# Values token by token, projections and attention as one flow, tables turned later

## The chip, the core and the metric

The program runs on one core of a Trainium2 chip. The metric is the device time of one execution, in microseconds. Five engines run their own in-order instruction streams and meet only at semaphores: TensorE (PE; its weight loads are shown as PEld), VectorE (DVE), ScalarE (ACT), GpSimd (POOL) and SyncE (SP), which issues all the transfers here.

## What is computed

Four sequences (B = 4) of 1024 tokens of width 128, all in f32. The first layer is a linear attention, the second a product-key expert layer:

```python
Q = layer_norm(x @ Wq + bq, ...); K = layer_norm(x @ Wk + bk, ...); V = layer_norm(x @ Wv + bv, lnv_g, lnv_b)
phiQ, phiK = tanh(Q @ Wphi_q + bphi_q) + 1, tanh(K @ Wphi_k + bphi_k) + 1
alpha = softmax(mean(Q) . K / sqrt(D)) * Lq          # one weight for each key and head, and a zero key ahead
attn = (phiQ @ (phiK * alpha).T @ V) / (phiQ @ sum(phiK * alpha) + EPS)
attn = layer_norm(attn + gamma * conv(attn), ...)    # grouped convolution of 5 taps along the tokens
x = layernorm(x + attn + mlp(attn) + x)              # MLP of 512
sim = (rmsnorm(x) @ wq.T) . keys                     # then the top 16 of 32 x 32 in each of 8 heads
out = layernorm(x + sum over the chosen experts of gelu(xn . table_down) * softmax(score) * table_up)
```

## The kernel before

Activations lie with the 128 features on the partitions, 4096 tokens along the free dimension, in chunks of 512 (one PSUM bank, eight banks in all). The stages follow one another; two waits of all four engines for one another (`fence`) stand among them: behind setup, and behind the projections.

*Setup.* SP loads x and all weights in a fixed order (L315 to L331). TensorE turns the four samples (`turn_x`), the vectors, the keys and the table `down` by products with the identity (L552 to L564); ScalarE copies them out of PSUM; eight products make `keymat`, the query weights times the keys (L568 to L571), and five expand the convolution's taps (L573). VectorE centres the square weights and W2 and makes constants such as `sel` (L1091 to L1123). Then `fence` 1. `LOOP_ALIGN` (L67, L1085) puts that many increments of an otherwise unused semaphore ahead of VectorE's code.

*Projections* (L579 on TensorE, L885 on ScalarE, L1129 on VectorE): a loop over the four samples. For the two chunks of each sample and for values, queries and keys: a product over 512 columns, Square on ScalarE, a mean over the features by a product with `mean_m`, Ln and Exp for the inverse root, and two VectorE operations that normalise and apply gain and bias (L1138, L1143). The values are then turned back to token rows on TensorE (L594) and copied (L900) to `vrow`. Then `fence` 2.

*Attention* (L598, L905, L1150): a loop over two pairs of samples. Scores of the keys, their maximum (L1160), Exp (L908), tanh of the key features (L912), their product (L1166), tanh of the query features (L917), turning the weighed keys (L620), copying them out (L920), keys by values (L627), sums of the keys (L1177) and the two block-diagonal matrices `ksm` and `kvm`. Then for each sample denominators and numerators (L641), Ln and Exp of the denominator (L928, L930) and three VectorE operations that divide (L1194, L1196, L1199). POOL splits the result into two parts of lower precision (`split_att`, L405, L407).

*Behind it*, all untouched but for the tables: the convolution (L653 to L655), the MLP (L671 to L682), variances of its output (L689), Ln and Exp of them (L962 to L967), the normalised rows `x2T` and `xnT` (L1246, L1248), the first score products (`scores`, from rows that SP copies out of `xnT`), then two groups of 16 tiles of 128 tokens: first the hidden values of all 1024 experts (`hidden_blocks`, L696, with GELU at L976 and L982), then `tile` by `tile` the choice and weighing of experts, in loops of two tiles on every engine.

## Time and profile before

| | us |
|---|---|
| median of 3 runs (846.33 to 852.02) | 847.01 |
| the profiled execution | 848.89 |
| its span | 847.1 |
| busy in the span: TensorE, ScalarE, VectorE, POOL | 791.3, 692.1, 640.1, 380.2 |

The profiled execution is one run with a recorder; the span goes from its first to its last instruction. Busy times are sums over the whole span, so they hide that the stages have different limits. Line numbers are those of the kernel before. L535 and L538 are the helpers that issue most products and all the turns, so the stage must be read from the time, not from the line. Each f32 product shows as two passes.

### The profile page before, as it was taken

Reading aid. Unit: us, or ns where it says so; the run is one execution under the profiler, and the core shown is the slowest. Engines: PE = TensorE matmul, PEld = TensorE weight load, DVE = VectorE, ACT = ScalarE, POOL = GpSimd, SP = SyncE. Lnnn points to the kernel's source line nnn. Section 1 sums busy time; section 2 is a strip of 40 time slices with the busy share of each in tenths; the row PEclk is TensorE's granted clock in tenths of the full one; section 3 lists DMA queues with packets and bytes.
Section 4 is the critical chain, followed back from the end, with each engine's and each line's share of the span. In section 5 each row is a group of like instructions: output and inputs, shape, how many; then the busy total and the mean of one; then the engine's idle time right before and its main releaser. Section 6 shows DMA issues by size and latency. Waiting matters only on the chain.

```text
span 847.1 us, 18975 instructions
## 1 busy us (share of the span) xinstructions
PE 791.3 (93%) x4515; PEld 609.6 (72%) x4515; DVE 640.1 (76%) x3413; ACT 692.1 (82%) x1207; POOL 380.2 (45%) x449
## 2 busy tenths in 40 slices
PE   5896889989969799999999999998999999999997
PEld 4332454756638688888888888776888888888886
DVE  3357556782177699999999999705999999999982
ACT  3787444455488899999999999788999999999996
POOL 0100004505333456565655657533565656556552
PEclk9999899999989999999999999999999999999999
DMA  8000000000000000000000000000000000000000
GB/s 222 1 0 0 0 1 0 0 1 0 0 9 8 7 5 17 10 9 19 9 9 12 16 9 11 20 4 7 5 18 10 9 19 9 9 13 15 6 8 14
DMA packets 23192, 11.43 MB, mean 13 GB/s; under 512 B 2396, under 2 KB 23024, under 8 KB 23152
## 3 DMA queue, kind: packets, MB, share of 16 engines
q1 hardware_dynamic: 23152, 10.98, 4.7%
q8 instruction: 15, 0.25, 0.1%
q14 instruction: 25, 0.20, 0.1%
HBM read 4.68 MB, written 2.10 MB: 8 GB/s over the span
## 4 chain that ended last, share of the span: by engine, by line
PE 82%; ACT 7%; DVE 5%; issue 3%; DMA 1%; SPq 1%; POOL 0%; DVEq 0%; ACTq 0%; POOLq 0%
PE ps L538 26%; PE ps L535 14%; PE ps L728 11%; PE ps L734 9%; PE ps L770 7%; PE ps L679 3%; PE ps L696 2%; PE ps L698 2%; PE ps L697 2%; ACT arena L892 1%; ACT arena L896 1%; PE ps L653 1%; PE ps L654 1%; PE ps L655 1%; DVE arena L1138 1%
## 5 line engine op out<-in xcount | busy, mean ns | idle before, releaser
L538 PE MATMUL ps<-ident,arena 128*128 128x128 f32 x1933 | 294.7, 275 | 9.6 <-DMA arena<-in_x 9.3
L538 PEld LDWEIGHTS ps<-ident,arena 128*128 128x128 f32 x1933 | 243.0, 142 | 51.5 <-issue 8.4
L1006 ACT ACTIVATE arena<-ps,arena 128x512 f32<-128x512 f32 x384 | 276.3, 720 | 1.2 <-PE ps L734 1.1
L999 ACT ACTIVATE arena<-ps,arena 128x512 bf16<-128x512 f32 x384 | 273.9, 714 | 2.0 <-PE ps L728 1.2
L728 PE MATMUL ps<-sel,att_lo 128*128 128x512 f32 x384 | 191.8, 500 | 1.1 <-ACT arena L1006 0.7
L469 POOL TENSOR_TENSOR arena<-arena 128x512 f32<-128x512 f32 x128 | 131.7, 1051 | 105.2 <-DVE arena L1293 100.4
L734 PE MATMUL ps<-arena,neg_ident 128*128 128x512 bf16 x384 | 146.8, 382 | 7.7 <-ACT arena L999 7.7
L1361 DVE SCALAR_TENSOR_TENSOR arena<-ps,arena 128x512 f32<-128x512 f32 x128 | 95.7, 748 | 47.3 <-PE ps L535 46.9
L478 POOL TENSOR_TENSOR arena<-arena 128x512 f32<-128x512 f32 x64 | 81.9, 1279 | 103.4 <-DVE arena L1361 103.3
L728 PEld LDWEIGHTS ps<-sel,att_lo 128*128 128x128 f32 x384 | 73.2, 191 | 19.3 <-ACT arena L1006 13.1
L770 PEld LDWEIGHTS ps<-up,arena 128*128 128x128 f32 x512 | 76.1, 191 | 8.3 <-DVE arena L1368 2.0
L770 PE MATMUL ps<-up,arena 128*128 128x128 f32 x512 | 76.9, 275 | 1.6 <-DVE arena L1368 1.6
L535 PE MATMUL ps<-sel,att_lo 128*128 128x512 f32 x128 | 72.4, 566 | 0.0
L1272 DVE MAX8 arena<-arena 128x8 f32<-128x32 f32 x512 | 63.0, 178 | 0.3 <-issue 0.2
L405 POOL CAST att_hi<-arena 128x1028 fp32r<-128x1028 f32 x4 | 4.2, 1040 | 116.5 <-DVE arena L1199 104.6
L1368 DVE TENSOR_TENSOR arena<-ps,arena 128x512 f32<-128x512 f32 x64 | 43.7, 683 | 14.7 <-PE ps L538 14.4
L1306 DVE MATCH_REPLACE8 arena<-arena 128x66 f32<-128x66 f32 x256 | 50.8, 212 | 0.0
L734 PEld LDWEIGHTS ps<-arena,neg_ident 128*128 128x128 bf16 x384 | 37.6, 98 | 14.5 <-ACT arena L999 7.2
L535 PE MATMUL ps<-keymat,arena 128*128 128x256 f32 x128 | 41.5, 410 | 6.5 <-DMA arena<-xnT 3.9
L1354 DVE CAST att_lo<-ps 128x512 fp32r<-128x512 f32 x64 | 43.9, 686 | 3.2
L535 PE MATMUL ps<-arena,wsq 128*128 x80 | 39.8, 632 | 5.6 <-DVE arena L1143 3.6
L448 POOL TENSOR_TENSOR att_hi<-arena,att_hi 128x512 fp32r<-128x512 f32 x32 | 41.0, 1282 | 2.6
(183 smaller groups left out, 1381.8 us busy)
## 6 DMA issues: line engine op xcount, KB each, us to landing
arena<-in_x SPq DMA_DIRECT2D x4, 512.0 KB, 6.5
arena<-xnT SPq DMA_DIRECT2D x32, 64.0 KB, 1.8
arena<-x2T SPq DMA_DIRECT2D x32, 64.0 KB, 1.9
out<-arena SPq DMA_DIRECT2D x32, 64.0 KB, 1.6
arena<-in_table_down SPq DMA_DIRECT2D x1, 512.0 KB
arena<-in_ffn_wq SPq DMA_DIRECT2D x1, 512.0 KB, 7.4
w<-in_W SPq DMA_DIRECT2D x2, 256.0 KB, 5.3
up<-in_table_up SPq DMA_DIRECT2D x1, 512.0 KB, 6.0
```

Source lines behind the costliest of these rows:

```text
L469: g.tensor_tensor(wgt[k].rearrange("p (i j) -> p i j", j=KEYS), euv[:, d, 0, hf * HI:(hf + 1) * HI].unsqueeze(2).broadcast_to([P, HI, KEYS ...
L478: g.tensor_tensor(wgt[hf * ND], wgt[hf * ND], wgt[hf * ND + 1], ALU.add).then_inc(S["d_sum"], 1)
L535: return mm(dst, lhsT, rhs, start=True, stop=True)
L538: return mm(dst, src, idn, is_transpose=True, start=start, stop=stop, skip_group_check=True)
L728: mm(ps[:, n % RING, :], splitT[q][:, h, :], sel[:, hf * HALF:(hf + 1) * HALF], start=True, stop=False, skip_group_check=True).then_inc(S[ ...
L734: mm(ps[:, n % RING, :], neg_ident[:, :], pen[n % 2], start=False, stop=True, skip_group_check=True).then_inc(S["a_acc"], 1)
L770: mm(ps[:, 7, 0:P], ztT[q][:, n, :], up[:, n, :], start=(n == 0), stop=False, skip_group_check=True)
L999: f(pen[n % 2], ps[:, n % RING, :], ACT.Relu, bias=cutb[q][:, h:h + 1], scale=-BIG).then_inc(S["a_pen"], 1)
L1006: f(mexp[n % 2], ps[:, n % RING, :], ACT.Exp, bias=nbias[q][:, h:h + 1]).then_inc(S["a_exp"], 1)
L1272: ins = v.max(top[q][:, h, s, 0:8], sim[q][:, h, s, :])
L1306: heads(lambda h: v.match_replace(out=cand2[:, h, :], in_to_replace=best[:, h, 0:8], in_values=cand[:, h, :], imm_value=LOWEST))
L1361: v.scalar_tensor_tensor(out=wgt[k], in0=ps[:, 4, :], scalar=tau[q][:, h:h + 1], in1=wgt[k], op0=ALU.is_ge, op1=ALU.mult).then_inc(S["d_cu ...
```

## The change

Values are computed token by token: the sample's turned chunk is the stationary operand and the centred weights the moving one, so that the result has tokens on the partitions and needs no turning back. Its variance is a sum of squares along the free dimension (VectorE), and one scale for each token. The value bias comes in as a product of ones with a row; gain and bias of the value normalisation are applied later to the small product of keys by values (`weighted_values`).

Queries and keys are handled 1024 columns at a time in one work buffer each (`square`, `scale_of`, `normal`). Both `fence`s go. Each engine runs the four samples as straight code in an order of its own, with semaphores of each buffer; the turns of the next sample stand between the products of this one, and half of the copies of x move to VectorE. Attention is rewritten as functions of one sample, called in an interleaved order, with fixed banks (`S_BANK`, `F_BANK`).

The loads of the keys, of `down` and of the query weights move behind `split_att` on SP, into the buffer that held the attention rows; their turning, `keymat` and the split of `down` move behind the MLP. VectorE's constants for later stages move into sample 0 (`later_setup`: seven short ones and `sel`), the taps' expansion into sample 1 (`conv_setup`), the centring of W2 into sample 2 (`w2_setup`). The operations in `greatest`, `weigh_keys`, `key_sums`, `add_one` are those of L1160 to L1180, `weighted_values` has two short operations more than L1184, and the division is as before with semaphores of its own.

```diff
-LOOP_ALIGN = 48
...
+LOOP_ALIGN = 35
...
+            sp.dma_start(vrows, a["vectors"]).then_inc(S["vec_in"], 16)
+            sp.dma_start(wsq[:, :, :], a["squares"].rearrange("n e f -> e n f")).then_inc(S["sq_in"], 16)
+            sp.dma_start(gamma1[:, :], a["gamma"]).then_inc(S["gamma_in"], 16)
             load_x(1)
...
+            sp.wait_ge(S["att_lo_ok"], B)
+            sp.wait_ge(S["table_room"], 2)
+            sp.dma_start(down, a["table_down"][0:NEXP, :].rearrange("(b r) d -> r b d", r=P)).then_inc(S["down_in"], 16)
+            sp.dma_start(wq_sb, a["ffn_wq"].rearrange("(n r) d -> r n d", r=P)).then_inc(S["wq_in"], 16)
+            for s in range(2):
+                sp.dma_start(kpad[64 * s:64 * s + 64, :, 64 * s:64 * s + 64], keys[s]).then_inc(S["keys_in"], 16)
...
-            fence(pool, 1)
+            pool.wait_ge(S["taps_ok"], 1)
             split_weights(taps, taps_hi, taps_lo)
+            pool.sem_inc(S["taps_split"], 1)
             pool.wait_ge(S["late_in"], 16 * 3)
             split_weights(w1, w1_hi, w1_lo)
-            fence(pool, 2)
+            pool.sem_inc(S["w1_split"], 1)
...
+            g.memset(kpad[0:64, :, 64:128], 0.0).then_inc(S["table_room"], 1)
...
+            g.memset(kpad[64:128, :, 0:64], 0.0).then_inc(S["table_room"], 1)
...
+            def turn_x(b, h, bank):
...
                 pe.wait_ge(S[f"x_in{b}"], 16)
-                need(pe, S["xT_done"], b - 1)
+                for n in range(4):
+                    ins = turn(ps[:, bank, n * P:(n + 1) * P], xin[b][:, 4 * h + n, :], ident[:, :])
+                ins.then_inc(S["x_turned"], 1)
...
+            def v_values(i, p):
+                c = i * 2 + p
+                x_ready(i, p)
+                mm(ps[:, V_BANK + p, :], ones_r, bias_r, start=True, stop=False, skip_group_check=True)
+                for n in range(4):
+                    ins = mm(ps[:, V_BANK + p, n * P:(n + 1) * P], xT[:, c * CH + n * P:c * CH + (n + 1) * P],
+                             wvqk[:, 0, :], start=False, stop=(n == 3), skip_group_check=True)
+                ins.then_inc(S["yv_full"], 1)
...
+            for i in range(B):
+                last = i == B - 1
+                if not i:
+                    pe.wait_ge(S["w_ok"], 1)
+                need(pe, S["q_free"], i)
+                for p in range(2):
+                    x_ready(i, p)
+                    one(ps[:, Q_BANK + p, :], wvqk[:, 1, :], chunk(xT, i * 2 + p)).then_inc(S["yq_full"], 1)
...
+                v_values(i, 0)
...
+                need(pe, S["v_done"], 2 * i)
+                if last:
+                    pe.wait_ge(S["wexp_ok"], 1)
+                    pe.wait_ge(S["gain_ok"], 1)
+                    tap_columns(V_BANK + 1, range(4), 0)
+                else:
+                    turn_x(i + 1, 1, V_BANK + 1)
+                pe.wait_ge(S["qsq_done"], i + 1)
+                need(pe, S["kln_ok"], i)
...
+                for p in range(2):
+                    one(ps[:, VAR_BANK + p, :], mean_m[:, :], qwork[:, p * CH:(p + 1) * CH]).then_inc(S["qvar_full"], 1)
+                need(pe, S["k_free"], i)
+                for p in range(2):
+                    one(ps[:, K_BANK + p, :], wvqk[:, 2, :], chunk(xT, i * 2 + p)).then_inc(S["yk_full"], 1)
...
+                if last:
+                    pe.wait_ge(S["taps_out"], 1)
+                else:
+                    x_ready(i + 1, 1)
+                v_values(i, 1)
+                pe.wait_ge(S["v_done"], 2 * i + 1)
+                if last:
+                    tap_columns(V_BANK, range(4, TAPS), 4)
+                else:
+                    turn_x(i + 1, 0, V_BANK)
+                pe.wait_ge(S["ksq_done"], i + 1)
+                pe.wait_ge(S["qln_ok"], i + 1)
+                for p in range(2):
+                    one(ps[:, VAR_BANK + p, :], mean_m[:, :], kwork[:, p * CH:(p + 1) * CH]).then_inc(S["kvar_full"], 1)
...
+            scores_of_keys(0)
+            features_of_keys(0)
+            scores_of_keys(1)
+            features_of_queries(0)
+            features_of_keys(1)
+            for b in range(2):
+                turn_keys(b)
+                scores_of_keys(b + 2)
+                keys_by_values(b)
+                features_of_queries(b + 1)
+                features_of_keys(b + 2)
+            turn_keys(2)
+            features_of_queries(3)
+            keys_by_values(2)
+            turn_keys(3)
+            denominators(0)
+            keys_by_values(3)
+            numerators(0)
+            for b in range(1, B):
+                denominators(b)
+                numerators(b)
+            pe.wait_ge(S["den_used"], 3)
+            pe.wait_ge(S["taps_split"], 1)
...
+            for c in range(CHUNKS - 2):
+                u_variance(c)
+            pe.wait_ge(S["keys_in"], 32)
+            pe.wait_ge(S["var_in"], 1)
+            for j in range(4):
+                ins = turn(ps[:, 2, j * P:(j + 1) * P], kpad[:, j, :], ident[:, :])
+            ins.then_inc(S["keys_turned"], 1)
+            pe.wait_ge(S["u_done"], 2 + CHUNKS)
+            for c in range(CHUNKS - 2, CHUNKS):
+                u_variance(c)
+            pe.wait_ge(S["down_in"], 16)
+            pe.wait_ge(S["var_in"], 2)
+            for n in range(EB):
+                ins = turn(ps[:, 4 + n // 4, (n % 4) * P:(n % 4 + 1) * P], down[:, n, :], ident[:, :])
+            ins.then_inc(S["down_turned"], 1)
+            pe.wait_ge(S["wq_in"], 16)
+            pe.wait_ge(S["keyT_ok"], 1)
+            for s in range(2):
+                for j in range(4):
+                    dst = ps[:, 3, :].rearrange("p (h s k) -> p h s k", h=FH, s=2)[:, 2 * j:2 * j + 2, s, :]
+                    ins = one(dst, wq_sb[:, s * 4 + j, :], keyT[:, j, :, :, s])
+            ins.then_inc(S["keymat_full"], 1)
             pe.wait_ge(S["var_in"], PAIRS4)
+            pe.wait_ge(S["keymat_ok"], 1)
...
+                    pe.wait_ge(S["down_ok"], 1)
...
+            def row_scale(c):
+                act.wait_ge(S["vsum_ok"], c + 1)
+                cols = slice(4 * c, 4 * c + 4)
+                f(vrs[:, cols], vsum[:, cols], ACT.Ln, bias=LN_EPS, scale=1.0 / E).then_inc(S["vln_ok"], 1)
+                act.wait_ge(S["vln_ok"], c + 1)
+                f(vrs[:, cols], vrs[:, cols], ACT.Exp, scale=-0.5).then_inc(S["vrs_ok"], 1)
+            def v_square(c):
+                act.wait_ge(S["yv_full"], c + 1)
+                need(act, S["vsum_ok"], c - 1)
+                f(vsq[c % 2], ps[:, V_BANK + c % 2, :], ACT.Square).then_inc(S["vsq_done"], 1)
+            def square(bank, j, i, buf, full, free, done):
+                act.wait_ge(S[full], 2 * i + 2)
+                need(act, S[free], i)
+                f(buf, two(bank), ACT.Square, bias=cbias[:, j:j + 1]).then_inc(S[done], 1)
+            def scale_of(i, buf, full, ln, done):
+                act.wait_ge(S[full], 2 * i + 2)
+                f(buf, two(VAR_BANK), ACT.Ln, bias=LN_EPS).then_inc(S[ln], 1)
+                act.wait_ge(S[ln], i + 1)
+                f(buf, buf, ACT.Exp, scale=-0.5).then_inc(S[done], 1)
+            def last_scales(i):
+                row_scale(2 * i + 1)
+                scale_of(i, kwork, "kvar_full", "kln_ok", "krs_ok")
+            for i in range(B):
+                if i:
+                    last_scales(i - 1)
+                square(Q_BANK, 1, i, qwork, "yq_full", "qn_ok", "qsq_done")
+                v_square(2 * i)
+                row_scale(2 * i)
+                scale_of(i, qwork, "qvar_full", "qln_ok", "qrs_ok")
+                square(K_BANK, 2, i, kwork, "yk_full", "kn_ok", "ksq_done")
+                v_square(2 * i + 1)
+                if i + 1 < B:
+                    x_out(i + 1, 0, V_BANK)
+                else:
+                    act.wait_ge(S["taps_full"], 2)
+                    f(taps[:, 4, :], ps[:, V_BANK, 0:P], ACT.Identity).then_inc(S["taps_out"], 1)
+            last_scales(B - 1)
...
+            weights_of_keys(0)
+            tanh_of_keys(0)
+            weights_of_keys(1)
+            tanh_of_queries(0)
+            tanh_of_keys(1)
+            for b in range(2):
+                turned_keys_out(b)
+                weights_of_keys(b + 2)
+                tanh_of_queries(b + 1)
+                tanh_of_keys(b + 2)
+            turned_keys_out(2)
+            tanh_of_queries(3)
             act.preload_act_table_set("natural_log_exp_and_others")
+            turned_keys_out(3)
             for b in range(B):
...
+                inverse(b)
...
+            def v_out(c):
+                dve.wait_ge(S["vrs_ok"], c + 1)
+                v.tensor_tensor(chunk(vrow, c).rearrange("p (n e) -> p n e", e=E),
+                                ps[:, V_BANK + c % 2, :].rearrange("p (n e) -> p n e", e=E),
+                                vrs[:, 4 * c:4 * c + 4].unsqueeze(2).broadcast_to([P, 4, P]),
+                                ALU.mult).then_inc(S["v_done"], 1)
...
+            def normal(i, bank, j, name, buf, dst, ready, free, ok):
+                dve.wait_ge(S[ready], i + 1)
+                v.scalar_tensor_tensor(out=buf, in0=two(bank), scalar=cbias[:, j:j + 1], in1=buf,
+                                       op0=ALU.add, op1=ALU.mult).then_inc(S[free], 1)
+                dve.wait_ge(S[free], i + 1)
+                v.tensor_scalar(dst[:, i * L:(i + 1) * L], buf, vc(name + "_g"), vc(name + "_b"), ALU.mult,
+                                ALU.add).then_inc(S[ok], 1)
...
+            for i in range(B):
+                if i:
+                    v_out(2 * i - 1)
+                    normal_k(i - 1)
+                if i + 1 < B:
+                    dve.wait_ge(S["x_turned"], X_ORDER.index((i + 1, 1)) + 1)
+                    v.tensor_copy(chunk(xT, i * 2 + 3), ps[:, V_BANK + 1, :]).then_inc(S["xT_done"], 1)
+                else:
+                    dve.wait_ge(S["taps_full"], 1)
+                    v.tensor_copy(taps[:, 0:4, :].rearrange("p k e -> p (k e)"), ps[:, V_BANK + 1, :]).then_inc(S["taps_out"], 1)
+                v_sum(2 * i)
+                if i == 0:
+                    later_setup()
+                if i == 1:
+                    conv_setup()
+                v_out(2 * i)
+                normal(i, Q_BANK, 1, "lnq", qwork, qn, "qrs_ok", "q_free", "qn_ok")
+                v_sum(2 * i + 1)
+                dve.wait_ge(S["qn_ok"], i + 1)
+                do(v.tensor_reduce(qsum[:, i:i + 1], qn[:, i * L:(i + 1) * L], AX.X, ALU.add))
+                v.scalar_tensor_tensor(out=qmat[i], in0=group_m[:, :], scalar=1.0 / (L * float(HD) ** 0.5),
+                                       in1=qsum[:, i:i + 1].broadcast_to([P, P]), op0=ALU.mult,
+                                       op1=ALU.mult).then_inc(S["qmat_ok"], 1)
+                if i == 2:
+                    w2_setup()
+            v_out(2 * B - 1)
...
+            dve.wait_ge(S["rows_in"], 32)
+            greatest(0)
+            normal_k(B - 1)
+            dve.wait_ge(S["taps_out"], 2)
+            v.tensor_tensor(taps[:, PAD, :], taps[:, PAD, :], centre[:, :], ALU.add).then_inc(S["taps_ok"], 1)
+            dve.wait_ge(S["phi0_act"], 1)
+            do(v.tensor_scalar(phi0[:, :], phi0[:, :], 1.0, None, ALU.add))
+            greatest(1)
+            for b in range(2):
+                weigh_keys(b)
+                key_sums(b)
+                add_one(b)
+                greatest(b + 2)
+                weighted_values(b)
+            weigh_keys(2)
+            key_sums(2)
+            add_one(2)
+            weigh_keys(3)
+            weighted_values(2)
+            key_sums(3)
+            add_one(3)
+            weighted_values(3)
...
+            dve.wait_ge(S["keys_turned"], 1)
+            v.tensor_copy(keyT.rearrange("p j a k h -> p (j a k h)"), ps[:, 2, :]).then_inc(S["keyT_ok"], 1)
...
+                if j == 0:
+                    dve.wait_ge(S["keymat_full"], 1)
+                    v.tensor_copy(keymat[:, :], ps[:, 3, :]).then_inc(S["keymat_ok"], 1)
                 if j + 3 < PAIRS4:
                     var_in(j + 3)
+                if j == 1:
+                    dve.wait_ge(S["down_turned"], 1)
+                    hi = down_hi[:, :, :].rearrange("p n e -> p (n e)")
+                    v.tensor_copy(hi, two(4)).then_inc(S["down_hi_ok"], 1)
+                    dve.wait_ge(S["down_hi_ok"], 1)
+                    v.tensor_tensor(down_lo[:, :, :].rearrange("p n e -> p (n e)"), two(4), hi.bitcast(F32),
+                                    ALU.subtract).then_inc(S["down_ok"], 1)
```

## Rows read from the trace of the kernel before

**Rows 1.** Stretches: us; busy PE, PEld, DVE, ACT, POOL (count); clock, DMA, GB/s.

```profile
0.00:24.30 24.30, 12.51 (x75) 11.16 (x76) 8.44 (x25) 8.79 (x15) 2.27 (x14) 1.00 0.73 193
24.30:86.40 62.10, 51.41 (x128) 20.18 (x128) 34.67 (x54) 47.16 (x82) 3.82 (x4) 0.95 0.00 0
52.40:66.20 13.80, 12.61 (x32) 4.84 (x32) 8.54 (x14) 11.32 (x21) 0.00 (x0) 1.00 0.00 0
86.40:126.90 40.50, 36.29 (x149) 21.35 (x150) 22.86 (x46) 18.97 (x26) 0.00 (x0) 0.95 0.00 1
235.00:254.00 19.00, 12.75 (x31) 7.36 (x29) 15.38 (x12) 17.84 (x19) 6.61 (x5) 0.82 0.04 10
279.00:530.00 251.00, 247.57 (x1675) 209.56 (x1676) 233.41 (x1517) 237.83 (x439) 150.26 (x184) 0.99 0.04 11
```

**Rows 2.** Timeline of setup: start, us, engine and line, operation, idle before.

```profile
4.68 1.94 PE L538 MATMUL ps<-ident,arena 128*128 128x128 f32 x8 [4.68 <-DMA arena<-in_x]
...
24.30 7.11 PE L535 MATMUL ps<-arena,wsq 128*128 x12 [2.02 <-DVEq L294]
```

**Rows 3.** Chain that ended last, end of attention: start, us, what.

```profile
134.91 1.03 ACT arena L928
...
135.97 1.07 ACT arena L930
...
138.32 1.25 DVE arena L1196
...
141.16 0.49 PE ps L653
...
141.65 0.23 PE ps L654
...
148.41 0.86 PE ps L535 x2
```

**Rows 4.** Groups of one projection round: busy us, mean ns, idle before.

```profile
L888 ACT ACTIVATE arena<-ps,cbias 128x512 f32<-128x512 f32 x6 | 4.1, 687 | 2.0 <-PE ps L535 2.0
...
L1143 DVE TENSOR_SCALAR arena<-arena,vcol 128x512 f32 x4 | 2.2, 546 | 0.6 <-DVE arena L1138 0.5
...
L538 PE MATMUL ps<-ident,arena 128*128 128x128 f32 x8 | 1.0, 272 | 0.0
```

**Rows 5.** The same view of the attention stage.

```profile
L627 PE MATMUL ps<-arena 128*128 x64 | 7.7, 278 | 2.9 <-ACT arena L920 2.9
...
L917 ACT ACTIVATE arena<-ps,vcol 128x1024 f32 x4 | 4.5, 1114 | 4.3 <-PE ps L535 4.3
...
L1172 DVE TENSOR_SCALAR arena<-arena x4 | 2.8, 690 | 0.8 <-ACT arena L917 0.8
...
L909 ACT ACTIVATE arena<-arena 128x1 f32<-128x1 f32 x4 | 0.8, 192 | 0.0
```

**Rows 6.** The same view of setup.

```profile
L1097 DVE TENSOR_TENSOR sel<-selxy 128x1024 fp32r<-128x1024 f32 x1 | 1.2, 1225 | 0.0
```

**Rows 7.** The page's costliest groups: a copy from PSUM.

```profile
L1354 DVE CAST att_lo<-ps 128x512 fp32r<-128x512 f32 x64 | 43.9, 686 | 3.2
```

**Rows 8.** The same view of two stretches around the second barrier.

```profile
80.00:86.40 6.40, 0.00 (x0) 0.00 (x0) 5.19 (x9) 2.10 (x4) 0.00 (x0) 0.78 0.00 0
86.40:90.20 3.80, 3.75 (x5) 1.69 (x6) 0.00 (x0) 0.38 (x1) 0.00 (x0) 0.50 0.01 2
```

**Rows 9.** Timeline behind the MLP.

```profile
240.62 1.21 DVE L1246 TENSOR_TENSOR x2T<-arena 128x1024 f32<-128x1024 f32 x1
...
247.70 2.21 DVE L1246 TENSOR_TENSOR x2T<-arena 128x1024 f32<-128x1024 f32 x1
...
255.50 2.06 ACT L976 ACTIVATE arena<-ps 128x512 f32<-128x512 f32 x4
```

**Rows 10.** The page's DMA queues and issues.

```profile
q14 instruction: 25, 0.20, 0.1%
...
arena<-xnT SPq DMA_DIRECT2D x32, 64.0 KB, 1.8
```

545 lines of the change are left out of this document (257 added, 288 removed).

## The prediction

> **What bounds the kernel now.** I read the busy times by stage first [rows 1]. The reader is to see two kinds of stage. From 279 us on TensorE is busy 247.6 of 251 us; the experts' tiles are bound by TensorE and the change doesn't touch them. The first three stages are the opposite: in 0 to 24.3 us TensorE works 12.5 us, in 24.3 to 86.4 us 51.4 of 62.1, in 86.4 to 126.9 us 36.3 of 40.5, and no other engine is full either. They are bound by waits. Then the chain that ended last, around the end of attention [rows 3]: Ln, Exp and three VectorE passes stand one behind the other for one batch, and the convolution's first product starts at 141.16. From there the chain is TensorE products in a row, 0.23 us each in single-pass form, up to the end of the MLP. So the quantity to forecast is one: when does the convolution start? Everything behind it moves along, apart from what the tables add near 235 us.
>
> **What the change removes, adds and moves.** All times below are of this one execution. Unit prices: a f32 product over 512 columns is two passes, 0.86 us [rows 3]. ScalarE over 1024 columns: Ln 1.03, Exp 1.06 [rows 3], with a bias operand 1.11 [rows 5]; over 512, 0.69 [rows 4]; a 1-column pass 0.19 [rows 5]. VectorE: a product over 1024 columns 1.25 [rows 3], from PSUM too, a copy of 512 from PSUM 0.69 [rows 7]; sums and scaled copies of 512 columns, and those of W2, I take at the same 0.69. A gain-and-bias pass over 512 took 0.55 [rows 4]; over 1024 the trace has only one with a constant, 0.69 [rows 5], so it lies between 0.69 and 1.10, and I take 0.8, nearer the second form's fixed part spread over twice the columns. A dependent VectorE step adds 0.15 (four waits of L1143 for L1138 are 0.5 to 0.6 [rows 4]); a hop between two operations showed 0.03 from L928's end to L930 [rows 3], and I take 0.05.
>
> *Setup.* Before, the first projection waits at 24.3 for a barrier of all engines, behind every table [rows 2]. After, it needs sample 0 turned (TensorE starts on it at 4.68 and takes 1.94 [rows 2]), the vectors turned and copied, and the square weights, 0.33 MB queued right behind sample 0: at the 193 GB/s of this stage [rows 1] 1.7 us, landed near 6.4. Centring them is three VectorE operations, about 1.45 us: 7.9. The vectors run alongside: turned at 6.9, three copies of 0.19 behind two of ScalarE's chunk copies, then two small products: 8.5. I take **8.5** for the first query product, 8.0 to 11.5 as ends (the late one if the squares land only behind sample 1).
>
> *A round of projections.* A round before takes 13.8 us, with TensorE busy 12.6, ScalarE 11.3 and VectorE 8.5 of it; the window 52.4 to 66.2 is one of three alike [rows 1]. TensorE after: eight 0.86 products (queries, keys and the two variances), two value chunks of four 128-column products at 0.24 (64 passes in 7.7 us [rows 5]) plus one bias product of 0.23, and eight turns of 0.13 (1.0 us for eight [rows 4]): 6.9 + 2.4 + 1.0 = 10.3. ScalarE: two squares 2.2, two of half the width 1.4, Ln and Exp twice 4.2, a copy 0.6, four tiny passes 0.8: 9.2. VectorE: two normalisings 4.1, five passes over 512 3.5, the query sum over 1024 and its spread 1.5: 9.1. None comes near 13.8, so the round is set by a loop of waits. Following the two in-order programs, ScalarE and VectorE hand work to and fro: normalising the last keys 1.25 + 0.15 + 0.8 = 2.2, the copy of the next half sample 0.69, the value sum 0.69, the row scale (two tiny passes) 0.45, Ln and Exp of the queries 2.1, normalising the queries 2.2, value sum 0.69, row scale 0.45, Ln and Exp of the keys 2.1: 11.6, with ten hops of 0.05 **12.05**. The ends are 10.3 (TensorE alone) and 13.8 (no better than now).
>
> Round 0 has no keys ahead of it, but carries the later constants on VectorE, 2.6 us of which 1.2 is `sel` [rows 6]. Its chain: 8.5, query product 1.7, values 1.2, square 0.7, copy and sum 1.3, constants 2.6, values out 0.7, normalising 2.2, sum and scale 1.15, Ln and Exp 2.1: 22.2. To that I add 1.2 for half clock, 23.4: after 6.4 us without work TensorE ran at 0.50 for its next 3.8 us [rows 8], and the first dense stretch here has sparse work ahead of it as well. The convolution's expansion in round 1 falls into a wait of VectorE (ScalarE is still in Ln and Exp of the queries) and costs nothing; without that cover it is 1.5. Centring W2 (two passes of 0.69, a tiny one and gaps, 1.7) sits ahead of the values and keys of round 2 and has no cover: 1.7. So the last Exp ends at 23.4 + 3 x 12.05 + 1.7 = 61.2, and TensorE is done with the last variance 2.7 before that, at **58.5**.
>
> *Attention.* Before, 86.4 to 141.16, two pairs behind a barrier. After, per batch TensorE does the turn 1.04, scores, query and key features 1.72 each and keys by values 1.92: 8.1. VectorE: 22.9 us for four batches now [rows 1], 5.7 each, and two more short operations on the gain and bias, about 6.9 with gaps. ScalarE 19.0 for four [rows 1], 4.7 each. So TensorE sets the pace if order allows it: twelve double products 20.6, four turns 4.2, four keys by values 7.7, and eight double products of numerators and denominators 13.8, together 46.2. Walking the order with the prices above leaves 1.0 us idle, at the first keys' weighing, and slacks of about 0.6 us elsewhere. The fourth division ends 52.4 behind the start, but the convolution's first two outputs need it only after 7 us of their own products. Start of the convolution: 58.5 + 47.2 = **105.7**, 35.5 earlier than 141.2. If the 0.6 slacks are too small, four rounds lose about 1 us each.
>
> POOL's splits of taps and W1 now fall into this stage. A VectorE product took 1.21 us by itself and 2.21 with POOL beside it [rows 9]. At most that is one microsecond on each of the two operations that POOL's 4 us can meet, 2 us; while POOL split the attention rows, L1196 with its two SBUF inputs took 1.25 [rows 3], so nothing is the lower end, and I take nothing, as that row is of this stage and the weighing of keys is its like. The Trainium skill's GPSIMD Engine Reference (Key points) says that POOL and VectorE share SBUF interfaces and contend when VectorE has two SBUF inputs; the slowed product has two. By that rule the attention stage would be up to 2 us longer.
>
> *The tables.* Turning the keys, the down table and the key matrix moves from setup into the stage behind the MLP, where ScalarE is busy 17.8 of 19.0 us with Ln and Exp, VectorE 15.4 and TensorE 12.8 [rows 1]. The loads are queued on SP behind the attention rows, 100 us ahead of their use, ahead of nothing that SP must send sooner. POOL fills the padding of the keys behind its last split, two short fills ahead of the MLP's first split, which waits for ScalarE anyway. VectorE gets four more operations: 0.69 + 0.69 + 1.25 + 1.25 with a wait of 0.7 for the key products and 0.15 between the last two, 4.7 us; about 2.6 of it fits into the 3.6 that VectorE was free there. The last normalised rows, which the first GELU waits for at 255.50 [rows 9], come 2.1 later. The first expert blocks wait for the split down table, to about 252.3, but the second scores held them at 254.2 anyway. **+2.0**; between 1 (only TensorE's part counts) and 4 (no cover).
>
> *Sum.* 848.9 (span 847.1 and 1.8 around it) - 35.5 + 2.0 = 815.4. The profiled execution lies 1.9 above the median of 847.0, so **813.5** for the median.
>
> **The rivals.** *TensorE becomes the bound in the rounds*: the ping-pong hides behind its 10.3 us. For it: its share is already 51.4 of 62.1 [rows 1]. Against it: the loop of waits is longer than 10.3 by four whole operations. Three rounds of 1.75 less: 808.
>
> *The waits take the old round's place*: each engine works in order, and one value sum in front of Ln and Exp holds ScalarE for 2 us a round; a little more of it gives 13.8. Three rounds of 1.75, four attention rounds of 1 and tables at 4: 825.
>
> *The experts' loops fetch code again.* Code lengths ahead of VectorE's loops change, and `LOOP_ALIGN` with them. Now the code fetches are few, 25 packets on the queue with the most of them [rows 10]. Two fetches a turn at about 1.8 us, the landing of a small transfer [rows 10], less the 2.2 us of VectorE that are free in two tiles (17.6 idle in the 16 tiles of 279 to 530 [rows 1]), cost 1.4 in each of 12 turns: 830. The Trainium skill's Runtime: NRT & Kernel Launch (Instruction fetch mechanics) says that a taken branch to code no longer resident waits for a fetch; by it the loops are the place to look.
>
> *The other side: TensorE's clock.* The flow makes TensorE's work sparser in the rounds, 10.3 in 12. Were it held at 0.50 as in [rows 8] through rounds and attention, 87 us of work would double, 900. It ends slower than now from 67 us at half clock on, where the loss passes 33.5. Against it: 51.4 busy of 62.1 with shorter gaps kept the clock mostly full.
>
> *The change does not do what it says*: a wait at the convolution on the taps' or W1's split holds the start. VectorE hands the taps over near 65, and POOL has 4 us of work on both, so they are ready 35 us before. It would take a loss of 25 to come within 1%: 838.5.
>
> **How the numbers follow.** Forecast 0.67, own range 806 to 821 (start 8.0 to 11.5, one slack, tables 1 to 4). TensorE bound 0.08, old round 0.15, loops 0.05, clock 0.02, no effect 0.03. The range to hold 8 in 10 goes from 803 to 829, taking in the bounds of rounds and attention. A change within 1%, 838.5 to 855.5, is about what a measurement of this kernel can't tell from none. Faster by more: 0.94; within: 0.04; slower: 0.02.
>
> **What would show it.** First query product at 8.5 (over 12 refutes the setup step); rounds of 12.05 with ScalarE idle ahead of the first row scale; TensorE near full from 58.5 to 105.7, the convolution's start there; first GELU of the experts 2 us later behind the MLP's end than now; and the same time for two tiles. I am wrong most likely where a small dependent operation sits in the ping-pong that I priced by a hop of 0.05, or where the first rounds stay at half clock for longer.

## The result and the profile after

| | before | after |
|---|---|---|
| median, us | 849.51 (4 runs, 846.33 to 852.19) | 812.88 (4 runs, 811.98 to 814.41) |
| the profiled execution | 848.89 | 813.57 |
| its span | 847.1 | 811.7 |

The ratio is 0.9576, with a 95% interval of 0.9550 to 0.9602. The stretches of the new kernel, in the columns of [rows 1]:

```profile
0.00:8.72 8.72, 3.62 (x16) 2.86 (x16) 2.06 (x7) 3.08 (x8) 1.48 (x12) 1.00 0.76 212
8.72:20.00 11.28, 11.28 (x26) 5.80 (x25) 5.18 (x13) 3.69 (x6) 0.00 (x0) 1.00 0.60 159
31.00:42.00 11.00, 11.00 (x43) 5.90 (x42) 9.02 (x12) 8.25 (x14) 0.00 (x0) 1.00 0.00 0
66.50:102.33 35.83, 35.32 (x154) 21.05 (x153) 30.27 (x55) 21.72 (x25) 5.61 (x4) 1.00 0.00 1
198.00:221.00 23.00, 17.28 (x66) 11.75 (x65) 20.89 (x34) 20.39 (x23) 8.82 (x7) 0.78 0.03 9
241.00:495.00 254.00, 248.69 (x1658) 211.16 (x1689) 235.02 (x1526) 240.41 (x443) 150.82 (x184) 0.99 0.04 11
495.00:541.00 46.00, 40.60 (x216) 33.51 (x216) 15.41 (x95) 35.12 (x60) 16.18 (x20) 0.96 0.04 11
```

The first query product comes at 8.72 instead of 24.30 [rows 2]. TensorE, which had idled 11 of 62 us in the projections and 4 of 40 in attention [rows 1], is now busy in all of a round (11.00 of 11.00, of which turns_twice below shows 0.3 to be room) and in 35.32 of 35.83 us of attention. The chain that ended last, around the end of attention (start, us, what), answers to [rows 3]:

```profile
95.05 1.03 ACT arena L1078
...
96.11 1.06 ACT arena L1080
...
97.20 1.24 DVE arena L1420
...
98.46 2.56 DVE arena L1423
...
101.05 1.24 DVE arena L1427
...
102.33 1.98 PE ps L554 x4
104.31 0.23 PE ps L753
...
111.30 0.86 PE ps L554 x2
```

The division chain is still there, here for the second sample, but it stands beside TensorE's last products. The variance product of the first convolution output, at 148.41 before, is now at 111.30. In the timeline of TensorE the first convolution product starts at 103.75, against 141.16.

Where the span changed, from mark to mark in both traces: up to the convolution's first product 141.16 to 103.75, **-37.41**; convolution and MLP, up to the first variance product behind the MLP, 92.97 to 92.67, -0.30; from there to the end of the first stage of hidden values 43.31 to 44.02, **+0.71**; the first group's tiles 274.75 to 275.07, +0.32; the second stage of hidden values 23.25 to 24.55, **+1.30**; the rest 271.66 to 271.64. Together -35.40, which is 811.7 - 847.1. Of the 37.41, 15.58 lie ahead of the first query product (24.30 to 8.72), 13.08 between it and the first scores of the keys (62.15 to 49.07) and 8.75 from there to the convolution (54.71 to 45.96). No run takes back the move of the tables out of setup, or the values token by token, by itself, so what each of these gives alone is not shown.

### The profile page after: what moved, and what is told of

Read it like the earlier page. It is cut to its first block, busy times and chain, and to the rows that moved or that the text cites. A ratio compares the mean times of both kernels' runs of the same rounds, so it can differ in the third digit from the quotient of the medians.

```text
span 811.7 us, 18593 instructions
## 1 busy us (share of the span) xinstructions
PE 775.6 (96%) x4461; PEld 609.0 (75%) x4525; DVE 648.2 (80%) x3415; ACT 673.9 (83%) x1173; POOL 380.9 (47%) x450
## 4 chain that ended last, share of the span: by engine, by line
PE 82%; DVE 10%; ACT 4%; issue 3%; POOL 1%; DMA 0%; DVEq 0%; POOLq 0%; ACTq 0%
PE ps L557 27%; PE ps L554 13%; PE ps L852 12%; PE ps L858 8%; PE ps L894 7%; PE ps L781 3%; PE ps L820 2%; PE ps L822 2%; PE ps L821 2%; DVE arena L1319 1%; PE ps L697 1%; PE ps L774 1%; PE ps L775 1%; PE ps L773 1%; ACT arena L1167 1%
## 5 line engine op out<-in xcount | busy, mean ns | idle before, releaser
L557 PE MATMUL ps<-ident,arena 128*128 128x128 f32 x1901 | 289.8, 274 | 5.1 <-DMA arena<-in_x 4.7
L557 PEld LDWEIGHTS ps<-ident,arena 128*128 128x128 f32 x1901 | 238.4, 141 | 44.6 <-issue 7.6
L1601 DVE SCALAR_TENSOR_TENSOR arena<-ps,arena 128x512 f32<-128x512 f32 x128 | 95.8, 749 | 49.0 <-PE ps L554 47.2
L858 PE MATMUL ps<-arena,neg_ident 128*128 128x512 bf16 x320 | 122.4, 383 | 1.6 <-ACT arena L1167 1.6
L1517 DVE MATCH_REPLACE8 arena<-arena 128x32 f32<-128x32 f32 x256 | 41.7, 176 | 0.0
L1150 ACT ACTIVATE arena<-ps 128x512 f32 x56 | 33.6, 600 | 6.4 <-PE ps L822 2.1
```

Source lines behind the costliest of these rows:

```text
L557: return mm(dst, src, idn, is_transpose=True, start=start, stop=stop, skip_group_check=True)
L858: mm(ps[:, n % RING, :], neg_ident[:, :], pen[n % 2], start=False, stop=True, skip_group_check=True).then_inc(S["a_acc"], 1)
L1601: v.scalar_tensor_tensor(out=wgt[k], in0=ps[:, 4, :], scalar=tau[q][:, h:h + 1], in1=wgt[k], op0=ALU.is_ge, op1=ALU.mult).then_inc(S["d_cu ...
```

## The experiments

Each run changes one thing in the new kernel unless it says otherwise. Executions of one kernel differ by up to 9 us: the new kernel, run again beside the last experiment (control), gave a median of 816.05 (6 runs, 811.47 to 817.51), a ratio of 0.9609 [0.9575, 0.9643]. So effects of 1 us are read from distances between marks in the profiled executions, and medians serve for the larger ones. In kernels that leave the stage alone, the way to the convolution repeats within 0.3 us and the way to the first GELU within 0.05. The stage's end varies from 44.01 to 44.71, and convolution and MLP, whose products no run changes, from 92.67 to 94.92, so these two show less. The marks: the end of the last Exp of the keys for sample 0 and for sample 3; from the latter to the convolution's first product; from the first variance product behind the MLP to the first GELU and to the end of the first stage of hidden values; the length of the second such stage.

| run | keys 0 | keys 3 | to convolution | to GELU | to stage's end | second stage | median | ratio to before |
|---|---|---|---|---|---|---|---|---|
| before | | | | 21.37 | 43.31 | 23.25 | 849.51 | |
| after | 25.92 | 60.15 | 43.60 | 22.82 | 44.02 | 24.55 | 812.88 | 0.9576 [0.9550, 0.9602] |
| control | 23.27 | 57.49 | 43.59 | 22.81 | 44.03 | 24.58 | 816.05 | 0.9609 [0.9575, 0.9643] |
| warm | 22.92 | 57.14 | 43.59 | 22.81 | 44.67 | 24.66 | 814.10 | 0.9577 [0.9511, 0.9643] |
| turns_twice | 27.26 | 62.04 | 43.58 | 22.81 | 44.56 | 24.72 | 815.13 | 0.9590 [0.9533, 0.9647] |
| w2_late | 23.66 | 56.90 | 43.58 | 22.81 | 44.34 | 24.59 | 813.06 | 0.9580 [0.9530, 0.9629] |
| barrier | 23.85 | 58.08 | 49.43 | 22.81 | 44.52 | 24.66 | 818.73 | 0.9643 [0.9592, 0.9694] |
| barrier_filled | 23.24 | 57.46 | 47.76 | 22.82 | 44.08 | 26.09 | 817.83 | 0.9640 [0.9616, 0.9663] |
| w1_late | 23.28 | 57.50 | 43.66 | 22.79 | 44.01 | 24.60 | 811.57 | 0.9565 [0.9529, 0.9601] |
| pool_late | 23.59 | 57.82 | 43.44 | 22.81 | 44.24 | 24.61 | 813.78 | 0.9590 [0.9569, 0.9612] |
| no_tables | 23.24 | 57.46 | 43.72 | 21.36 | 43.31 | 23.21 | 810.85 | 0.9554 [0.9520, 0.9589] |
| align48 | 23.13 | 57.35 | 43.59 | 22.81 | 44.71 | 24.85 | 815.40 | 0.9602 [0.9557, 0.9646] |
| filled | 23.65 | 57.86 | 43.59 | 22.84 | 44.05 | 23.22 | 810.16 | 0.9557 [0.9516, 0.9598] |
| best | 23.06 | 56.30 | 43.67 | 22.83 | 44.07 | 23.22 | 807.01 | 0.9510 [0.9477, 0.9542] |

### The start: does TensorE's clock make the first round late? (warm, control)

```diff
+            def warm(n):
+                for _ in range(n):
+                    turn(ps[:, K_BANK, 0:P], ident[:, :], ident[:, :])
+            warm(12)                       # ahead of the first turn_x
...
+            warm(2)                        # ahead of the wait for centre_ok
```

> Change from the new kernel: 14 turns of the identity into a bank that is still free, 12 from the moment the identity is written (1.5 us) to the first tokens' arrival and 2 behind the setup's gamma product, so that TensorE has no idle before its first query product. Theory A (the first round is late because TensorE runs at the 1.2 GHz level until about 16 us, passes of 0.94 us instead of 0.45, and the round hands that on): the rise comes earlier, the last Exp of keys round 0 ends at 23.4 to 24.2 instead of 25.9, all that follows keeps its distance, time 810.4 to 811.2 against 812.9. Rival B (the first round is set by the setup on VectorE and ScalarE, or the rise doesn't depend on what TensorE did before): last Exp at 25.9 and 812.9, within 0.4.

> The new kernel once more, unchanged, for the comparison with the next. All theories: 812 to 814. Theory A (the moment at which TensorE first rises to 2.4 GHz differs from execution to execution, 12 to 17 us): the last Exp of keys round 0 ends somewhere from 23.2 to 27.3, the rounds after it stay at 11.1, 11.1, 12.05 and attention at 43.6 from the last keys to the convolution. Rival B (the late start of the profiled execution belongs to the kernel): 25.9 again.

TensorE's timeline at the start (start, us, engine and line, passes), first of the new kernel's first profiled execution, then of warm:

```profile
8.72 3.78 PE L554 MATMUL ps<-arena,wsq 128*128 128x512 f32 x4
...
13.15 2.08 PE L591 MATMUL ps<-wsq,arena 128*128 128x128 f32 x8
...
15.87 2.50 PE L554 MATMUL ps<-arena,mean_m 128*128 128x512 f32 x4
18.21 1.88 PE L554 MATMUL ps<-arena,wsq 128*128 128x512 f32 x4
```

```profile
8.56 3.14 PE L554 MATMUL ps<-arena,wsq 128*128 128x512 f32 x4
...
12.05 1.16 PE L598 MATMUL ps<-wsq,arena 128*128 128x128 f32 x8
...
13.49 1.89 PE L554 MATMUL ps<-arena,mean_m 128*128 128x512 f32 x4
```

Four passes take 1.88 us at 2.4 GHz and 3.78 at 1.2. In the first execution the lower level lasts into the products of 15.87, in warm only to within the first four. The keys of sample 0 end 3.0 earlier, with the rounds behind as long as they were: theory A for the mechanism. But control has no turns ahead and ends them at 23.27, so 25.92 was a late rise of that execution, not the kernel's. Of the 11 profiled executions of kernels without `warm`, nine end them between 23.1 and 23.9 and two at 25.9 and 27.3. What the turns give against the usual start is 0.2 to 0.9, and best, with the same turns, ends these keys at 23.06, so they are worth little. In warm's median, 814.10 where theory A had 810.4 to 811.2, nothing of it is left: its profiled execution has 94.84 instead of 92.67 us in convolution and MLP, where the granted clock is 0.57 in 140.25 to 148.15 and stays at 1.00 in the new kernel's first one. Control's median of 816.05 is above the 812 to 814 that was expected for all theories.

### The rounds: ping-pong or TensorE? (turns_twice, w2_late)

```diff
+                if b:                      # turns_twice: the same four turns once more
+                    for n in range(4):
+                        ins = turn(ps[:, bank, n * P:(n + 1) * P], xin[b][:, 4 * h + n, :], ident[:, :])
```

> Change from the new kernel: each of the six groups of four token turns in the rounds is done twice (same bank, same result), 0.44 us of TensorE each, 0.88 in each of rounds 0 to 2; nothing on the ping-pong between ScalarE and VectorE is longer. Theory A (ping-pong sets the round at 11.08; TensorE's own work by the distances between its starts is 10.8, so 0.3 is free): rounds of 11.6 to 11.7, time 814.2 to 814.9. Rival B (as the prediction sized it, TensorE needs 10.3, 0.8 is free): rounds 11.1 to 11.2, time 812.9 to 813.3. Rival C (TensorE alone sets the round, its busy time fills it): rounds 11.9 to 12.0, time 815.4 to 815.7.

```diff
-                if i == 2:                 # w2_late
-                    w2_setup()
...
+            w2_setup()                     # behind the fourth division
```

> Change from the new kernel: the three VectorE operations that centre W2 (1.54 us) are taken out of round 2 of the projections and put behind VectorE's last step of attention, where it waits for the convolution's first variance. Prediction's price: the centring costs 1.7 in the rounds, so the last Exp of keys ends at 58.4 instead of 60.15 and the time is 811.2. Theory A (round 3 takes 0.95 longer than the others, and that is the centring's price): 59.2 and 811.9. Rival B (round 3 is longer for TensorE's taps, the centring is covered): 60.1 and 812.9.

From keys to keys the new kernel's rounds are 11.08, 11.10 and 12.05, those of turns_twice 11.64, 11.66 and 11.48, and those of w2_late 11.08 three times. With w2_late the last round loses 0.97: theory A, the centring costs that and not 1.7. With 0.88 more for TensorE the two rounds that hold the extra turns grow by 0.57: TensorE then sets the pace (ScalarE's Ln at 48.45 waits 0.46 for its variance product), and its own work in a round is 11.65 - 0.88 = 10.77. The 1.3 to 2.0 in all that theory A expected was wrong: the three distances add 0.55, since only two of them hold the turns. In the third, the 0.57 that VectorE had gained covers that much of the centring (12.05 - 0.57 = 11.48). A stretch of the timeline of ScalarE and VectorE in the new kernel shows what sets 11.08 otherwise:

```profile
37.04 1.28 DVE L1319 SCALAR_TENSOR_TENSOR arena<-ps,cbias,arena 128x1024 f32<-128x1024 f32 x1 [0.47 <-ACT arena L1023]
...
38.36 0.81 DVE L1322 TENSOR_SCALAR arena<-arena,vcol 128x1024 f32<-128x1024 f32 x1
39.09 0.68 DVE L1334 COPY arena<-ps 128x512 f32<-128x512 f32 x1
39.69 0.68 DVE L1307 TENSOR_REDUCE arena<-arena 128x4 f32<-128x512 f32 x1
40.40 0.21 ACT L1005 ACTIVATE arena<-arena 128x4 f32<-128x4 f32 x1 [1.73 <-DVE arena L1307]
40.64 0.21 ACT L1007 ACTIVATE arena<-arena 128x4 f32<-128x4 f32 x1
40.75 1.01 ACT L1021 ACTIVATE arena<-ps 128x1024 f32<-128x1024 f32 x1
...
41.79 1.06 ACT L1023 ACTIVATE arena<-arena 128x1024 f32<-128x1024 f32 x1
...
42.88 1.28 DVE L1319 SCALAR_TENSOR_TENSOR arena<-ps,cbias,arena 128x1024 f32<-128x1024 f32 x1 [1.31 <-ACT arena L1023]
```

ScalarE idles 1.73 us until VectorE's value sum, VectorE 1.31 until ScalarE's Exp: half a turn of the ping-pong in 5.84 us, without TensorE in it. The first row also shows what covered part of W2's centring: there VectorE waits 0.47 for ScalarE's Exp. The centring takes 1.53 (46.98 to 48.51 in the new kernel) and leaves no such wait behind it, so that 0.97 show.

### Attention: what the missing barrier gives (barrier, barrier_filled)

```diff
+            fence(eng)                     # barrier: all four engines, behind the last scales and keys
...
+            for n in range(36):            # barrier_filled only, on TensorE ahead of its fence
+                turn(ps[:, Q_BANK, 0:P], ident[:, :], ident[:, :])
```

> Change from the new kernel: one barrier of all four engines put back between the projections and attention (behind the last normalised keys). Theory A (attention's length is TensorE's own work, and the flow's gain at this place is the tail of the last keys behind TensorE's last variance product): scores of keys 0 start at 62.4 to 63.0 instead of 57.8, attention keeps its 46.3, so the convolution starts 4.6 to 5.2 later, time 817.5 to 818.1. Rival B (attention is set by VectorE's string of steps, which starts at the same point either way; TensorE only follows): the convolution starts 1 to 2 us later, time 814 to 815. Rival C (the idle of TensorE also costs clock): over 819, with products of attention at the 1.2 GHz level.

> Change from the run with the barrier: TensorE turns the identity 36 times into a free bank while it would wait at the barrier. Theory A (of the 5.8 that the barrier cost from the last keys to the convolution, 4.1 are the keys' tail that the flow hides and 1.7 are TensorE's first products behind the idle stretch at the 1.2 GHz level): first score products 1.88 instead of 3.62, the distance from the last keys' Exp to the convolution 47.6 to 47.9 instead of 49.43, time 816.8 to 817.2. Rival B (VectorE's string sets attention, TensorE's slow products are covered): distance 49.3 to 49.5, time 818.7.

The barrier makes the way from the last keys to the convolution 5.83 us longer; filling TensorE's wait takes 1.67 of that back. First score products on TensorE's timeline, first with the barrier, then filled:

```profile
60.35 3.62 PE L561 MATMUL ps<-arena 128*128 128x512 f32 x4 [4.47 <-DVEq L313]
```

```profile
59.74 1.98 PE L561 MATMUL ps<-arena 128*128 128x512 f32 x4 [0.55 <-DVEq L313]
```

So 4.16 of the barrier's price are the keys' tail that the flow lets run beside TensorE's first products, and 1.67 are those products at 1.2 GHz behind an idle stretch. The first scores start 2.28 behind the last Exp of the keys with the filled barrier and 2.36 ahead of it in the flow, 4.64 apart; attention then takes 45.48 instead of 45.96 (105.22 - 59.74), so TensorE's start passes on nearly whole. VectorE's string (rival B) would have covered most of it. The figure for theory A, 4.6 to 5.2, was made without the clock; rival C had the clock's mechanism right, but its time, over 819, is not reached by the median of 818.73. The median of barrier_filled, 817.83, lies above the 816.8 to 817.2 expected, while the distances are as theory A has them.

### POOL beside VectorE (w1_late, pool_late)

```diff
-            split_weights(w1, w1_hi, w1_lo)          # both runs: behind the four split_att
...
+            pool.wait_ge(S["pks_ok"], B)             # pool_late: ahead of the taps' split
```

> Change from the new kernel: POOL splits W1 (1.38 + 1.27 us) behind the four attention outputs, in the convolution, and not at the start of attention beside VectorE. Theory A (attention is TensorE's own 46 us, so a VectorE step of 1.99 us instead of 1.22 beside POOL costs nothing, as the prediction had it): the convolution starts at the same distance from the last keys within 0.2, the time is 812.9. Rival B (contention is on the path): that distance falls by 0.7 to 1.5, time 811.4 to 812.2. Rival C (the split meets VectorE's string in the convolution): the convolution takes 0.7 to 1.5 longer, time 813.6 to 814.4.

> Change from the new kernel: POOL splits the taps only behind the fourth weighing of keys, and W1 behind the attention outputs, so that nothing runs beside VectorE's first weighing. Theory A (the first weighing's 1.99 us is contention with POOL, but TensorE has other products then): the weighing takes 1.22, the distance from the last keys' Exp to the convolution stays 43.6 within 0.2, time within 0.3 of the new kernel's 812 to 816. Rival B (contention on the path): the distance falls by 0.5 to 1.2. Rival C (the late split of the taps holds the convolution, or meets the division's two-input passes): the distance grows by 0.5 to 2.

The first weighing of keys on VectorE's timeline, in the new kernel and in pool_late:

```profile
64.93 1.99 DVE L1365 SCALAR_TENSOR_TENSOR arena<-arena 128x1024 f32<-128x1024 f32 x1
```

```profile
62.60 1.23 DVE L1366 SCALAR_TENSOR_TENSOR arena<-arena 128x1024 f32<-128x1024 f32 x1
```

The 0.76 is contention with the taps' split: it goes when POOL is away, while w1_late, which moves W1's split alone, leaves that row at 1.99. The way to the convolution falls by 0.16 in pool_late and by nothing in w1_late. At this place contention is real and hidden.

Which of the two engines pays shows in POOL's rows. These are its passes beside the division, in the new kernel and then in the kernel before:

```profile
97.53 2.41 POOL L419 TENSOR_TENSOR att_lo<-arena,att_hi 128x1028 fp32r<-128x1028 f32 x1
...
103.45 3.49 POOL L419 TENSOR_TENSOR att_lo<-arena,att_hi 128x1028 fp32r<-128x1028 f32 x1
```

```profile
138.56 3.23 POOL L407 TENSOR_TENSOR att_lo<-arena,att_hi 128x1028 fp32r<-128x1028 f32 x1
```

VectorE's L1423 began at 98.46, inside the first of them, and took 2.56; it began at 103.44, just ahead of the second, and took 1.23 while POOL's pass took 3.49. In the kernel before L1196 began at 138.32, ahead of POOL's pass, and took 1.25 while that pass took 3.23. The weighing began at 64.93, inside the taps' pass of 64.31. In each of these meetings the pass that began second was the stretched one.

At the division contention may not be wholly hidden: L1423 takes 2.56 in the chain above while POOL splits the first sample's attention rows, against 1.23 for the sample before, and TensorE idles 0.44 ahead of the last numerators at 102.33. How much of the 0.44 is the contention wasn't tried.

### The tables' price (no_tables)

```diff
-            v.tensor_copy(keyT.rearrange("p j a k h -> p (j a k h)"), ps[:, 2, :]).then_inc(S["keyT_ok"], 1)
-                    v.tensor_copy(keymat[:, :], ps[:, 3, :]).then_inc(S["keymat_ok"], 1)
-                    v.tensor_copy(hi, two(4)).then_inc(S["down_hi_ok"], 1)
-                    v.tensor_tensor(down_lo[:, :, :].rearrange("p n e -> p (n e)"), two(4), hi.bitcast(F32),
-                                    ALU.subtract).then_inc(S["down_ok"], 1)
```

TensorE's turns and key products ahead of these copies go with them.

> Change from the new kernel: the tables are still loaded, but not turned behind the MLP (no turns of keys and down table, no key matrix products, none of the four VectorE copies of 3.8 us in all); key matrix and both halves of the down table hold constants from the start, so scores and hidden values are not the reference's. Prediction's price: 2.0 of the four copies show at the first GELU behind the MLP, so it starts 2.0 sooner after the MLP's end (22.66 in the new kernel's trace) and the time falls by 2.0 to 810.9. Theory A (all 3.8 stand on VectorE's string of steps that ends with the last normalised tokens, but ScalarE's string of logarithms and Exps and its table load end only 1.45 earlier): first GELU 21.2 behind the MLP's end, time 811.4. Rival B (the first hidden blocks at TensorE's lower level pace the stage, not VectorE): the stage's end moves by less than 0.4, time 812.5 to 812.9.

The first GELU comes 1.46 earlier, 21.36 behind the MLP's end, where the kernel before had 21.37. Behind the MLP in the new kernel, on the timeline of VectorE and ScalarE, and then in no_tables:

```profile
206.53 0.69 DVE L1482 COPY keymat<-ps 128x512 f32<-128x512 f32 x1 [0.61 <-PE ps L554]
...
211.72 1.21 DVE L1488 CAST down_hi<-ps 128x1024 fp32r<-128x1024 f32 x1
212.97 1.23 DVE L1490 TENSOR_TENSOR down_lo<-ps,down_hi 128x1024 fp32r<-128x1024 f32 x1
...
216.49 1.28 ACT L1137 ACT_TABLE_LOAD   x1
217.57 1.63 DVE L1478 SCALAR_TENSOR_TENSOR xnT<-arena,fgain 128x1024 f32<-128x1024 f32 x1
...
219.24 2.07 ACT L1144 ACTIVATE arena<-ps 128x512 f32<-128x512 f32 x4 [1.46 <-DVE xnT L1478]
```

```profile
215.59 1.28 DVE L1474 SCALAR_TENSOR_TENSOR xnT<-arena,fgain 128x1024 f32<-128x1024 f32 x1 [0.81 <-ACT arena L1130]
...
215.99 1.28 ACT L1132 ACT_TABLE_LOAD   x1
...
217.28 2.07 ACT L1139 ACTIVATE arena<-ps 128x512 f32<-128x512 f32 x4
```

With the tables ScalarE waits 1.46 for VectorE's last normalised rows; without them VectorE waits for ScalarE, and the GELU follows the table load at once. That is theory A. The stage's end moves by 0.71. The median of 810.85 would fit the prediction's 2.0 too, but it doesn't measure the tables: in the profiled execution the second stage of hidden values is 1.34 shorter (23.21; see below), and convolution and MLP, which have no tables in them, are 2.07 longer than in the new kernel (94.74).

### Where the loops lie (align48)

```diff
-LOOP_ALIGN = 35
+LOOP_ALIGN = 48
```

> Change from the new kernel: the 35 empty increments that VectorE makes at its start are 48 again, which shifts all of VectorE's code behind them. Theory A (the loops of the experts fit as they lie; no stretch of the new kernel's trace shows a wait for code): 812.9 within 0.5, two tiles 32.87, as in the kernel before. Rival B, the prediction's rival on code: the place of the loops costs time when it is off, 0.9 for two tiles, so up to 825 to 830. Rival C (the experts' second stage of hidden values is 1.3 longer than in the kernel before for where the code lies): 811.6.

The first group's tiles take 274.83 us (275.07 in the new kernel), and the packets of the two instruction queues are the same 25 and 17. So rival B, 0.9 for two tiles, did not appear, and rival C fell too, with 24.85 in the second stage. The median of 815.40 misses theory A's 812.9 within 0.5, but its ratio, 0.9602, is near that of control, 0.9609. The profiled execution has 94.92 us in convolution and MLP, with a granted clock of 0.57 in 140.49 to 148.40, and a stage's end 0.69 late.

### The second stage of hidden values (filled)

```diff
+            def filler(bank, n):
+                for _ in range(n):
+                    turn(ps[:, bank, 0:P], ident[:, :], ident[:, :])
...
+            filler(2, 12)                  # behind the key products; 36 more behind the first scores
...
+                    filler(4, 24)          # second group, ahead of hidden_values
```

> Change from the new kernel: TensorE turns the identity into a free bank where it idles, 48 turns behind the key matrix (206 to 214 us) and 24 ahead of the second group's hidden values (513 to 516 us). Theory A (the 1.6 us that the experts' first group takes longer than in the kernel before are products at the 1.2 GHz level behind that second idle stretch): the second stage of hidden values takes 23.2 to 23.4 instead of 24.55, with products of 0.40 us from its start; the first stage gains 0 to 0.7, since ScalarE's GELUs pace it; time 810.9 to 811.7. Rival B (the stage is longer for another reason: code, DMA or POOL): 24.5 and 812.9 or, with the turns in the way, up to 815.

TensorE at the start of that stage, in the new kernel and in filled:

```profile
515.94 0.79 PE L820 MATMUL ps<-xn_hi,down_hi 128*128 128x512 f32 x1 [2.88 <-ACT arena L1192]
516.52 0.63 PE L821 MATMUL ps<-xn_lo,down_hi 128*128 128x512 f32 x1
```

```profile
514.33 0.49 PE L825 MATMUL ps<-xn_hi,down_hi 128*128 128x512 f32 x1 [0.26 <-issue]
514.66 0.40 PE L826 MATMUL ps<-xn_lo,down_hi 128*128 128x512 f32 x1
```

Passes of 0.40 instead of 0.63, and the stage back at 23.22, the 23.25 of before: theory A. In both executions with the turns (filled and best) the stage takes 23.22; of the twelve profiled without them, only those of the kernel before and of no_tables are as short. The rest behind it was shorter in filled as well (270.28 instead of 271.64), where the granted clock is 1.00 in 537 to 542 and was 0.78 in 540 to 545 of the new kernel. It can't be put down to the turns, since best, with the same turns, has 0.77 in 534 to 539 and a rest of 271.40. The first stage gained nothing (22.84 and 44.05), though its clock went from 0.63 (214 to 220) to 1.00 (212 to 219): ScalarE's GELUs pace it, and the lower level there was covered.

### Together (best)

> Change from the new kernel: turns of the identity ahead of the first query product (14), behind the key matrix (48), ahead of the second group's hidden values (24) and, new, ahead of the first tile of the first group (28); W2's centring moved behind attention. Theory A (the parts add: 0.97 for W2, 2.6 for the clock in both stages of hidden values and behind the second, up to 1 for the start and up to 0.8 for the first tile's products at the lower level): last Exp of keys at 55.9 to 56.4, second stage of hidden values 23.2, time 807.0 to 809.3. Rival B (what is gained early is given back where the clock falls elsewhere, as between convolution and MLP): 809.5 to 812.

The median is 807.01, at 0.9510 [0.9477, 0.9542], below the interval of the new kernel beside it, 0.9609 [0.9575, 0.9643]. The last keys end at 56.30, the second stage takes 23.22, and the median lies at the lower end of theory A's range. That is faster than both kernels, 5.9 us below the new kernel's first median and 9.0 below control's. The parts did not add as expected, though: the rest behind the second stage gained 0.2 (271.40), the start next to nothing (keys of sample 0 at 23.06), and the first group's tiles 1.78 (273.29 instead of 275.07), where up to 0.8 was expected.

## Why the prediction came out as it did

The sum was 815.4 for the execution with the recorder, which took 813.57; 813.5 for the median, measured 812.88. The mechanism of the flow was right, several terms missed, and that the total came so close is in part luck. The convolution starts 1.95 sooner than the sum has it (103.75 against 105.7). Behind it the sum has +2.0 for the tables, and the traces have +2.01, of which +0.71 is the tables' stage and +1.30 a stage that the sum left alone.

- **First query product** 8.5: 8.72. Held.
- **Half clock at the start**, 1.2: the total of the first round held for the usual execution (keys of sample 0 at 23.1 to 23.9 against 23.4), by two small errors. In control the first four passes took 3.50, 1.62 more than at 2.4 GHz, and without that the round would end at 21.65 and not at the sum's 22.2. For the profiled execution, where TensorE rose late, the term was 2.5 short.
- **The round of 12.05** was mis-sized: 11.08. The ping-pong was there as described, but I charged 0.15 for each dependent VectorE step and added durations end to end. The rows show 0.04 (37.04 + 1.28 to 38.36) and starts ahead of the row before's end (39.09 + 0.68, the next at 39.69). Three rounds: -2.9.
- **TensorE's 10.3** was mis-sized the other way: 10.77. The rival of a TensorE bound therefore stood 0.3 below the ping-pong, and shortening the ping-pong alone would bring no more than that in a round.
- **The convolution's expansion at 0** held: the round that has it is as long as its neighbours. **W2's centring** was priced at 1.7, as having no cover, and cost 0.97: it is 1.53 long, and VectorE's wait for ScalarE's Exp did cover a part.
- **Last Exp of keys** 61.2, measured 60.15: +2.5 for the start, -2.9 for the rounds, -0.7 for W2. With the usual start it is 57.5. The total was close since errors of opposite sign met, which is luck.
- **Attention at 47.2** from TensorE's last variance product: 45.96 (57.79 to 103.75), TensorE-bound as forecast, with 0.44 idle instead of 1.0 and its products 0.7 below the sum of 46.2.
- **POOL's contention at nothing** was right in time and wrong in its reason. [rows 3] had a two-input division at 1.25 beside POOL's split of the attention rows, so I expected nothing; the weighing took 1.99 and a division 2.56. The two did meet in [rows 3], but there POOL's pass, which began second, was the stretched one, at 3.23. The Trainium skill's GPSIMD Engine Reference (Key points), which has POOL contend with VectorE where VectorE reads two SBUF inputs, agrees with 1.99 and 1.23. The weighing cost at most the 0.16 of pool_late, as TensorE was full.
- **The tables at +2.0**: +1.45 at the first GELU and +0.71 at the stage's end. Right mechanism, size off: 4.7 us of VectorE went in, but ScalarE's own string ends only 1.46 before.
- **Not foreseen**: +1.30 in the second stage of hidden values, which the change doesn't touch: the products at its start ran at 1.2 GHz. The prediction called the time behind the MLP unchanged but for the tables.

The rival on code fell with the tiles, 275.07 against 274.75, and with align48. The Trainium skill's Runtime: NRT & Kernel Launch (Instruction fetch mechanics), which has a taken branch to code no longer resident wait for a fetch, shows no effect here: the two instruction queues moved 25 and 17 packets in the whole span, and 25 and 15 before. The rivals of the old round and of no effect fell with the rounds and with the convolution's start. The rival on the clock came true only in small: a late rise, and falls of a few microseconds later on, as behind idle stretches.

## What to carry to other kernels

When a flow without barriers is forecast, price the string of waits between two engines by starts and not by durations, and compare it with the busiest engine's own starts: here both lay within 0.3 us, so a further gain needs both. The barrier cost the tail that it exposed and then the first products at the lower clock, here 4.16 and 1.67. The work that was moved behind the MLP cost only what it exceeded of the next engine's string there, 1.46 of 3.8 us at the first GELU. Where two engines contend, read the rows of both before calling a pass undisturbed: here the one that began second was stretched.

## What was not expected of the hardware

- The moment at which TensorE first goes to 2.4 GHz differs from execution to execution of one kernel, from within the first query products (3.50 for four passes in control) to the variance products at 17.0 (2.28 in turns_twice). The granted clock reads 1.00 in 8.72 to 20.00 although four passes took 3.78 us there, so at the start the level must be read from the passes.
- An idle stretch of 2.9 us ahead of the second stage of hidden values left the clock alone in the kernel before and in no_tables. In the ten other executions that didn't fill that gap, products behind it ran at 1.2 GHz, from the first on or, in align48, from the third; in barrier_filled this lasted longest, and the stage took 26.09. Turns of the identity in the gap kept 2.4 GHz both times. The Trainium skill's TensorE: Matmul & The Clock Gate (Part 1) ties the level to how busy TensorE has just been, and the filled gaps agree; why equal gaps differ stays open.
